# A decoder layer on eight cores: scaled branch kept in PSUM, last three blocks by token halves, half of a residual by TensorE, first block's product ahead of transposes

## The chip, the cores and the metric

The kernel runs on the 8 cores of one Trainium2 chip; each core computes one of the 8 batch elements, and no core waits for another. The metric is the device time in microseconds of the slowest core. The time before is the median of 3 runs: 144.08 us (143.97 to 144.33).

## What is computed

Per batch element: 512 tokens of 256 features (`x`) and 512 context tokens (`ctx_1024`), all fp32.

```python
x = _layernorm(x + linear_attention(x, ...))            # 16 heads of 16, rank-64 keys and values
x = _layernorm(x + softmax_attention(x, ctx_1024, ...)) # 16 heads of 16
x = _layernorm(x + ffn(x, ...))

def ffn(x, Wg, bg, Wi, Wo, A, B):                       # 1024 hidden features, 4 experts, rank 4
    scores = softmax(x @ Wg.T + bg)                     # the two best experts have weights w1, w2
    base = x @ Wi.T
    lora_e = (x @ A_e.T) @ B_e.T                        # per expert e
    h_e = relu(base + lora_e)
    return sum over the two best e of w_e * (h_e @ Wo.T)
```

The change touches the end of the second line (the residual and its norm) and the third line.

## The kernel before

The 512 tokens stand as 4 blocks of 128 (`j` = 0 to 3), in two halves `h` of 256. Each engine has a program of its own, written out by hand, and works through it in order; a `wait_ge` on a semaphore stops everything that stands behind it in that engine's program. There is no planner. PSUM has 8 banks of 512 fp32 columns.

**Second norm.** `project_out(c, j)` (L1251) multiplies the attention output of token block `j` with the output weights, as fp32 products of 128x256; banks MX[0] and MX[1] each take one token half. When a half is done (`wo2_done`), VectorE adds `x1b` (the residual with the bias) from SBUF into `x2` (L927), takes the statistics (`ln_stats`, L740), GpSimd computes the reciprocal root (`rsqrt_var`, L465), and the half is normalised: the first half by ScalarE (L698), the second by VectorE (L933). `keep_warm(0, 10)` puts ten matmuls that nobody reads into TensorE's program right behind the projections (L1416). `columns(h)` (L1394) transposes a normalised half into bank X2T_BANK[h]; ScalarE copies it out twice, as the rounded high part `x2T_part[0]` and as the whole `x2T` (L700 to L707); GpSimd makes the low part (L567).

**Feed-forward.** The hidden features are 8 blocks (`f` = 0 to 7) of 128. fp32 operands are split in a high and a low part, so a product is three matmuls per half of the contraction. `up(f)` (L1355) puts the base product of block `f` into bank `f % Z`, Z = 6: blocks 0 to 5 have banks at once, and blocks 6 and 7 must wait until banks 0 and 1 are free. `up_first(f)` adds the best expert's low-rank term (`z1_done`); ScalarE writes its relu to `hid` (L722, `h1_ready`); `up_second(f)` waits for that and adds the difference of the second expert's term (`z2_done`). VectorE then makes `t2` = relu of the bank times `rho_b` (w2/w1), in SBUF (L1007, `t2_ready`), and adds it to `hid` (L1010, `h_ready`). ScalarE copies the high part (`hid_high`, L714, `hid_hi`), GpSimd subtracts for the low part (L574, `hid_lo`); these parts have 3 buffers (HID), each free again when `down` of three blocks earlier is done (`down_done`). For block 7 VectorE makes both parts (L1015, L1017). `down(f, js)` (L1378) multiplies the parts with the output weights, 12 matmuls for all four token blocks, and accumulates in banks 6 and 7 over all `f`.

ScalarE's loop (L720) runs relu of block `f`, then `hid_high(f - 2)`. TensorE's loop (L1453) runs, for each `f`: `up_first(f + 2)`, `up_second(f)`, `up(f + 4)` if that is block 6 or 7, `down(f - 4)`. Behind the loop stand `down(4)` and `down(5)`, and then `down(6)` and `down(7)` for the first token half and for the second (L1461 to L1465).

**Tail.** When a token half of the output is complete (`y_done`), VectorE scales it by `w1` and adds `x2` (L1023), takes the statistics, and the half is normalised as above and stored (L429).

Of the kernel before, what the change touches and what calls it, by code (L numbers as in the profile page):

```python
# [14 lines left out]
ALU = mybir.AluOpType  # L15
ACT = mybir.ActivationFunctionType
# [53 lines left out]
def decoder_layer(nc, d):  # L70
# [28 lines left out]
    with ExitStack() as ctx:  # L99
# [106 lines left out]
        dlS = sb("dlS", [P, T], BF16)  # L206
        hid_part = [sb(f"hid_part{i}", [P, HID, T], F32R) for i in range(2)]

        x2T, t2 = attT, O
        rho_b = att[:, 0:T // D, :].rearrange("p j n -> p (j n)")  # L210
        hid = prob[:, :, :, :].rearrange("p u j t -> p (u j) t")
        fin = x1
# [71 lines left out]
        dl_done, dl_ready, rho_done, rho_ready = sem("dl_done"), sem("dl_ready"), sem("rho_done"), sem("rho_ready")  # L284
        z1_done, h1_ready, z2_done = sem("z1_done"), sem("h1_ready"), sem("z2_done")
        t2_ready, h_ready, y_done = sem("t2_ready"), sem("h_ready"), sem("y_done")
        last_hi, last_lo = sem("last_hi"), sem("last_lo")
        res_3 = sem("res_3")

        X2T_BANK = (OB, MX[1])  # L290
# [292 lines left out]
        def _(act):  # L583
# [110 lines left out]


            act.wait_ge(shift_ready[1], 1)
            for j in range(NT // 2):
                nc.scalar.activation(x2[:, j, :], x2[:, j, :], ACT.Identity, bias=shift[1][:, j:j + 1],  # L698
                                     scale=rstd[1][:, j:j + 1]).then_inc(x2_act, 1)
            for h in range(2):  # L700
                act.wait_ge(x2T_done, h + 1)
                columns = ps[:, X2T_BANK[h], :].rearrange("p (c t) -> p c t", c=C)
# [17 lines left out]
            for f in range(FC):  # L720
                act.wait_ge(z1_done, f + 1)
                nc.scalar.activation(hid[:, f, :], ps[:, f % Z, :], ACT.Relu).then_inc(h1_ready, 1)  # L722
                if f >= 2:
                    hid_high(f - 2)
            hid_high(FC - 2)

            act.wait_ge(shift_ready[2], 1)
            for j in range(NT // 2):
# [5 lines left out]
        def _(dve):  # L734
# [5 lines left out]
            def ln_stats(k, src, h):  # L740
                for j in (2 * h, 2 * h + 1):
                    nc.vector.bn_stats(stats[k][:, j, :], src[:, j, :]).then_inc(st_ready[k], 1)  # L742
                dve.wait_ge(st_ready[k], 2 * (h + 1))
                for j in (2 * h, 2 * h + 1):
                    nc.vector.bn_aggr(mv[k][:, j, :], stats[k][:, j, :]).then_inc(mv_ready[k], 1)
                dve.wait_ge(mv_ready[k], 2 * (h + 1))
                js = slice(2 * h, 2 * h + 2)
                nc.vector.tensor_scalar(vareps[k][:, js], mv[k][:, js, 1], LN_EPS, None, ALU.add)\  # L748
                    .then_inc(ve_ready[k], 1)
                nc.vector.tensor_scalar(nmean[k][:, js], mv[k][:, js, 0], -1.0, None, ALU.mult)\  # L750
                    .then_inc(nmean_ready[k], 1)
# [170 lines left out]
                normalise(NG - 1, LAST_BANK[h], slice(2 * h, 2 * h + 2), NG + h, last_att2)  # L922

            dve.wait_ge(x1b_ready, 1)
            for h in range(2):
                dve.wait_ge(wo2_done, h + 1)
                nc.vector.tensor_tensor(x2[:, 2 * h:2 * h + 2, :], ps[:, MX[h], :].rearrange("p (a n) -> p a n", a=2),  # L927
                                        x1b[:, 2 * h:2 * h + 2, :], ALU.add).then_inc(res_2, 1)
                dve.wait_ge(res_2, h + 1)
                ln_stats(1, x2, h)  # L930
            dve.wait_ge(rstd_ready[1], 2)
            for j in range(NT // 2, NT):
                nc.vector.tensor_scalar(x2[:, j, :], x2[:, j, :], mv[1][:, j, 0:1], rstd[1][:, j:j + 1], ALU.subtract,  # L933
                                        ALU.mult).then_inc(x2_dve, 1)


            made = [0]
# [66 lines left out]
            dve.wait_ge(rho_ready, 1)  # L1004
            for f in range(FC):
                dve.wait_ge(z2_done, f + 1)
                nc.vector.scalar_tensor_tensor(t2[:, f % 2, :], ps[:, f % Z, :], 0.0, rho_b, ALU.max, ALU.mult)\  # L1007
                    .then_inc(t2_ready, 1)
                dve.wait_ge(t2_ready, f + 1)
                nc.vector.tensor_tensor(hid[:, f, :], hid[:, f, :], t2[:, f % 2, :], ALU.add).then_inc(h_ready, 1)  # L1010

            last = FC - 1
            dve.wait_ge(h_ready, FC)
            dve.wait_ge(down_done, last - HID + 1)
            nc.vector.tensor_copy(hid_part[0][:, last % HID, :], hid[:, last, :]).then_inc(last_hi, 1)  # L1015
            dve.wait_ge(last_hi, 1)
            nc.vector.tensor_tensor(hid_part[1][:, last % HID, :], hid[:, last, :],  # L1017
                                    hid_part[0][:, last % HID, :].bitcast(F32), ALU.subtract).then_inc(last_lo, 1)

# [14 lines left out]
        def _(pe):  # L1034
# [216 lines left out]
            def project_out(c, j):  # L1251
# [6 lines left out]
                if c == C - 1 and a == 1:  # L1258
                    ins.then_inc(wo2_done, 1)

            def last_out_rows(h):

                pe.wait_ge(last_o, h + 1)
                for t in (2 * h, 2 * h + 1):
                    last = nc.tensor.transpose(ps[:, LAST_BANK[h], chunk(t)], O[:, (NG - 1) % 2, chunk(t)], ident[:, :])
                last.then_inc(last_oT, 1)
# [77 lines left out]
            last_att2_columns(1)  # L1344
            for j in range(NT // 2):
                project_out(1, j)
            project_out(0, 3)
            for j in range(NT // 2, NT):
                project_out(1, j)

# [4 lines left out]
            def up(f, halves=(0, 1), parts=(0, 1, 2)):  # L1355

                if f >= Z:
                    pe.wait_ge(t2_ready, f - Z + 1)
                ts = slice(halves[0] * T // 2, (halves[-1] + 1) * T // 2)
                for n in parts:  # L1360
                    a, w = PARTS[n]
                    for c in range(C):
                        nc.tensor.matmul(ps[:, f % Z, ts], w_i_part[w][:, c * F + f * P:c * F + (f + 1) * P],  # L1363
                                         x2T_part[a][:, c, ts], start=(n == 0 and c == 0 and halves[0] == 0), stop=False,
                                         skip_group_check=True)
# [12 lines left out]
            def down(f, js=range(NT)):  # L1378
                for n, (a, w) in enumerate(PARTS):
                    if n == 0:  # L1380
                        pe.wait_ge(*((hid_hi, f + 1) if f < FC - 1 else (last_hi, 1)))
                    if n == 2:
                        pe.wait_ge(*((hid_lo, f + 1) if f < FC - 1 else (last_lo, 1)))
                    for j in js:
                        last = nc.tensor.matmul(ps[:, Z + j // 2, (j % 2) * D:(j % 2 + 1) * D],  # L1385
                                                hid_part[a][:, f % HID, chunk(j)], w_out_part[w][:, f * D:(f + 1) * D],
                                                start=(f == 0 and n == 0 and j % 2 == 0), stop=(f == FC - 1 and n == 2),
                                                skip_group_check=True)
# [4 lines left out]

            def columns(h):  # L1394

                pe.wait_ge((x2_act, x2_dve)[h], NT // 2)
                for a in range(2):
                    for c in range(C):
                        at = c * T // 2 + a * P
# [16 lines left out]
            keep_warm(0, 10)  # L1416
            columns(0)
            keep_warm(0, 2)
            columns(1)
            pe.wait_ge(x2T_hi, 1)  # L1420
            for f in range(2):
                up(f, (0,), (0, 1))
            gate(0)
            gate(1)
            up(2, (0,), (0, 1))
# [27 lines left out]
            for f in range(FC):  # L1453
                if f + 2 < FC:
                    up_first(f + 2)
                up_second(f)
                if Z <= f + 4 < FC:
                    up(f + 4)
                if f >= DOWN_LAG:
                    down(f - DOWN_LAG)  # L1460
            for f in range(FC - DOWN_LAG, FC - 2):  # L1461
                down(f)
            for js in ((0, 1), (2, 3)):
                for f in range(FC - 2, FC):
                    down(f, js)  # L1465


# [41 lines left out]
```

## Time and profile before

| | us |
|---|---|
| profiled execution, device time | 143.97 |
| its span, slowest of 8 cores (140.5 to 141.8) | 141.8 |
| TensorE busy | 128.2 (90%) |
| VectorE busy | 99.2 (70%) |
| ScalarE busy | 73.0 (51%) |
| GpSimd busy | 64.3 (45%) |
| median of the 3 runs | 144.08 |

The device time is 2.2 us above the span of the slowest core, the time ahead of the first and behind the last instruction that the profile shows. Busy shares are averages over stages with different limits. Starts are in us from the begin of the span; PE is TensorE, PEld its weight loads, DVE VectorE, ACT ScalarE, POOL GpSimd. The ends of matmuls are modelled, so the distance from one start to the next says more on TensorE's pace than the duration of one.

### The profile page before, as it was taken

To read this page: it belongs to the slowest core of one execution; us is meant where nothing else is said; L and a number is where in the kernel's file an instruction comes from. 1 tells how busy PE (TensorE), PEld (TensorE's weight loads), DVE (VectorE), ACT (ScalarE), POOL (GpSimd) and SP (SyncE) were. 2 spreads that over 40 slices of the span, in tenths; PEclk is the share of its full clock that TensorE was granted. 3 is DMA by queue.
4 is the path that set the end of the run, shared out by engine and by line. 5 is a ranking of instruction groups with operands and counts; after the bars stand their busy time and mean duration, and the time that the engine had idled before them with its cause. 6 is when DMAs were issued, how large, how long until landed. Compare 5 with 4: busy or idle time off the path is not lost.

```text
span 141.8 us, 2171 instructions; the slowest of 8 cores (140.5 to 141.8 us)
## 1 busy us (share of the span) xinstructions
PE 128.2 (90%) x748; PEld 68.9 (49%) x748; DVE 99.2 (70%) x229; ACT 73.0 (51%) x110; POOL 64.3 (45%) x103
## 2 busy tenths in 40 slices
PE   6999999988899999999999999999979989999900
PEld 2234676755436433322332223326549954799900
DVE  2004576976898998989898974582843939999782
ACT  3017604163267789797779776844073026663030
POOL 6899491544709624256570600000245001999230
PEclk9999999999999999999999999999999999999996
DMA  4549940232232321992000000000000000000003
GB/s 123 156 145 227 299 136 0 74 106 82 96 111 99 107 103 27 295 306 34 0 5 0 0 0 0 5 0 0 0 0 5 2 0 0 0 5 0 0 0 148
DMA packets 8968, 9.55 MB, mean 67 GB/s; under 512 B 2237, under 2 KB 7613, under 8 KB 8958
## 3 DMA queue, kind: packets, MB, share of 16 engines
q1 hardware_dynamic: 8526, 9.09, 21.4%
q10 hardware_dynamic: 432, 0.33, 1.0%
q8 instruction: 6, 0.10, 0.3%
q14 instruction: 4, 0.03, 0.1%
HBM read 5.94 MB, written 0.52 MB: 46 GB/s over the span
## 4 chain that ended last, share of the span: by engine, by line
PE 70%; DVE 18%; ACT 5%; issue 3%; POOL 2%; POOLq 1%; DVEq 0%
PE ps L1232 10%; PE ps L1191 8%; PE ps L1363 8%; PE ps L1220 8%; DVE nm L830 7%; PE ps L1385 7%; PE ps L1059 5%; PE ps L1038 3%; PE ps L1044 2%; PE ps L1075 2%; DVE stats L742 2%; PE ps L1126 2%; PE ps L1256 2%; PE ps L1132 2%; PE ps L1375 2%
## 5 line engine op out<-in xcount | busy, mean ns | idle before, releaser
L830 DVE TENSOR_REDUCE nm<-ps 128x1 f32<-128x512 f32 x64 | 40.7, 685 | 5.1 <-PE ps L1191 5.1
L679 ACT ACTIVATE prob<-ps 128x1024 f32<-128x1024 f32 x32 | 32.1, 1022 | 8.8 <-PE ps L1220 8.3
L1191 PE MATMUL ps<-KS,QS 96*128 96x512 bf16 x64 | 21.9, 381 | 1.9 <-ACT QS L596 1.0
L1220 PE MATMUL ps<-QS,KS 99*128 99x512 bf16 x64 | 18.8, 380 | 0.0
L574 POOL TENSOR_TENSOR hid_part<-prob,hid_part 128x512 fp32r<-128x512 f32 x7 | 11.9, 1737 | 11.5 <-ACT hid_part L596 11.5
L1232 PE MATMUL ps<-prob,V 128*32 128x512 f32 x128 | 16.8, 604 | 0.0
L1191 PEld LDWEIGHTS ps<-KS,QS 96*128 96x128 bf16 x64 | 6.1, 96 | 18.3 <-DVE nm L830 12.0
L468 POOL TENSOR_TENSOR rstd<-vareps,half 128x2 f32<-128x2 f32 x4 | 2.8, 695 | 26.0 <-DVE vareps L748 25.9
L1385 PE MATMUL ps<-w_out_part,hid_part 128*128 128x256 f32 x96 | 12.5, 289 | 0.0
L1363 PE MATMUL ps<-x2T_part,w_i_part 128*128 128x256 f32 (+1 forms) x72 | 12.5, 327 | 0.0
L1385 PEld LDWEIGHTS ps<-w_out_part,hid_part 128*128 128x128 f32 x96 | 12.0, 189 | 0.3
L596 ACT ACTIVATE QS<-ps 3x512 bf16<-3x512 bf16 (+1 forms) x18 | 10.6, 587 | 2.7 <-PE ps L1155 1.8
L1059 PE MATMUL ps<-warm 128*128 128x512 bf16 x32 | 10.1, 450 | 1.2 <-DVE warm L735 1.2
L1363 PEld LDWEIGHTS ps<-x2T_part,w_i_part 128*128 128x128 f32 x72 | 10.2, 190 | 1.2 <-issue 0.2
L764 DVE SCALAR_TENSOR_TENSOR qT<-qexp,qT 128x512 f32<-128x512 f32 x2 | 1.4, 685 | 10.6 <-ACT qexp L601 10.6
L1220 PEld LDWEIGHTS ps<-QS,KS 99*128 99x128 bf16 x64 | 5.6, 98 | 6.2 <-issue 2.6
L1010 DVE TENSOR_TENSOR prob<-prob,O 128x512 f32<-128x512 f32 x8 | 7.8, 972 | 0.3
L526 POOL CAST nm_part<-nm 128x8 bf16<-128x8 f32 x6 | 1.1, 191 | 14.3 <-DVE nm L830 14.3
L596 ACT ACTIVATE hid_part<-prob 128x512 fp32r<-128x512 f32 x7 | 4.4, 633 | 4.9 <-PE ps L1385 3.1
L458 POOL MEMSET KS<- 3x8192 bf16 x1 | 6.9, 6919 | 0.1
L596 ACT ACTIVATE attT<-ps 128x512 f32<-128x512 f32 (+1 forms) x6 | 2.9, 490 | 7.3 <-PE ps L1104 5.5
L1059 PEld LDWEIGHTS ps<-warm 128*128 128x128 bf16 x32 | 3.4, 111 | 6.4 <-issue 3.2
(192 smaller groups left out, 212.0 us busy)
## 6 DMA issues: line engine op xcount, KB each, us to landing
KS<-k_part SPq DMA_DIRECT2D x24, 64.0 KB, 2.6
QS<-q_part SPq DMA_DIRECT2D x18, 64.0 KB, 2.6
w_i<-in_ffn_WiT SPq DMA_DIRECT2D x1, 1024.0 KB, 6.8
w_out<-in_ffn_WoT SPq DMA_DIRECT2D x1, 1024.0 KB, 10.3
xT<-in_xT SPq DMA_DIRECT2D x2, 256.0 KB, 4.4
ctxT<-in_ctxT SPq DMA_DIRECT2D x1, 512.0 KB, 4.9
x<-in_x SPq DMA_DIRECT2D x1, 512.0 KB, 8.3
out<-x SPq DMA_DIRECT2D x2, 256.0 KB, 2.1
```

The lines of the kernel that those rows point to most:

```text
L458: step(nc.gpsimd.memset(KS[ROWS:MROWS, :, :], 1.0))
L574: nc.gpsimd.tensor_tensor(hid_part[1][:, f % HID, :], hid[:, f, :], hid_part[0][:, f % HID, :].bitcast(F32), ALU.subtract).then_inc(hid_lo, 1)
L596: return nc.scalar.activation(dst, src, ACT.Copy)
L679: nc.scalar.activation(prob[:, u % PROBS, 2 * i:2 * i + 2, :], ps[:, SC[p % 2]:SC[p % 2] + 2, :], ACT.Exp, scale=SCALE).then_inc(exp_done, 1)
L830: nc.vector.reduce_max(nm[:, g % 2, t, j:j + 1], ps[:, RING_BANK["max", n], :], AX_X, negate=True)\
L1010: nc.vector.tensor_tensor(hid[:, f, :], hid[:, f, :], t2[:, f % 2, :], ALU.add).then_inc(h_ready, 1)
L1059: nc.tensor.matmul(ps[:, bank, :], warm[:, 0:P], warm[:, :], start=True, stop=True)
L1191: nc.tensor.matmul(ps[:, bank, :], QS[0:ROWS, slot(g, j), chunk(t)], KS[0:ROWS, slot(g, j), :], start=True, stop=True).then_inc(mx_done, 1)
L1220: last = nc.tensor.matmul(ps[:, SC[p % 2] + a, :], KS[0:MROWS, head, chunk(kt)], QS[0:MROWS, head, :], start=True, stop=True)
L1232: last = nc.tensor.matmul(ps[32 * j:32 * j + 32, VALUE_BANK[g], :], V[:, kt, GH * g + j, :], prob[:, u % PROBS, j, :], start=(kt == 0), st ...
L1363: nc.tensor.matmul(ps[:, f % Z, ts], w_i_part[w][:, c * F + f * P:c * F + (f + 1) * P], x2T_part[a][:, c, ts], start=(n == 0 and c == 0 an ...
L1385: last = nc.tensor.matmul(ps[:, Z + j // 2, (j % 2) * D:(j % 2 + 1) * D], hid_part[a][:, f % HID, chunk(j)], w_out_part[w][:, f * D:(f + 1 ...
```

## The change

Six edits in one diff.

- `t2` is no longer a tile in SBUF: VectorE writes the scaled relu over its own input in PSUM, and adds it to `hid` from there. The bank is free only after the addition, so `up(6)` and `up(7)` wait for `h_ready` in place of `t2_ready`, and stand one step later in TensorE's loop (`f + 3` for `f + 4`).
- The high part of block 7 is copied by ScalarE like the others (`hid_high(FC - 1)`), no longer by VectorE.
- `down(5)` joins `down(6)` and `down(7)` in the order by token halves.
- The residual of token blocks 2 and 3 is added by TensorE: `residual_2(j)` multiplies `x1b` with the identity into bank MX[1]. VectorE takes the statistics of these blocks from PSUM and normalises them from there.
- Of the first half ScalarE normalises block 0 alone, VectorE block 1; `columns(0)` waits for both.
- `up(0)` of the first half (its two matmuls with the high part of x2, for each half of the contraction) stands ahead of `columns(1)` in TensorE's program.

```diff
 # ScalarE
             act.wait_ge(shift_ready[1], 1)
-            for j in range(NT // 2):
-                nc.scalar.activation(x2[:, j, :], x2[:, j, :], ACT.Identity, bias=shift[1][:, j:j + 1],
-                                     scale=rstd[1][:, j:j + 1]).then_inc(x2_act, 1)
+            nc.scalar.activation(x2[:, 0, :], x2[:, 0, :], ACT.Identity, bias=shift[1][:, 0:1],
+                                 scale=rstd[1][:, 0:1]).then_inc(x2_act, 1)
...
             hid_high(FC - 2)
+            hid_high(FC - 1)
 # VectorE
-            for h in range(2):
-                dve.wait_ge(wo2_done, h + 1)
-                nc.vector.tensor_tensor(x2[:, 2 * h:2 * h + 2, :], ps[:, MX[h], :].rearrange("p (a n) -> p a n", a=2),
-                                        x1b[:, 2 * h:2 * h + 2, :], ALU.add).then_inc(res_2, 1)
-                dve.wait_ge(res_2, h + 1)
-                ln_stats(1, x2, h)
+            dve.wait_ge(wo2_done, 1)
+            nc.vector.tensor_tensor(x2[:, 0:2, :], ps[:, MX[0], :].rearrange("p (a n) -> p a n", a=2), x1b[:, 0:2, :],
+                                    ALU.add).then_inc(res_2, 1)
+            dve.wait_ge(res_2, 1)
+            ln_stats(1, x2, 0)
+            def norm_2(j, src):
+                nc.vector.tensor_scalar(x2[:, j, :], src, mv[1][:, j, 0:1], rstd[1][:, j:j + 1], ALU.subtract,
+                                        ALU.mult).then_inc(x2_dve, 1)
+            dve.wait_ge(wo2_done, 2)
+            for j in (2, 3):
+                nc.vector.bn_stats(stats[1][:, j, :], ps[:, MX[1], (j - 2) * D:(j - 1) * D]).then_inc(st_ready[1], 1)
+            dve.wait_ge(rstd_ready[1], 1)
+            norm_2(1, x2[:, 1, :])
+            ln_finish(1, 1)
             dve.wait_ge(rstd_ready[1], 2)
-            for j in range(NT // 2, NT):
-                nc.vector.tensor_scalar(x2[:, j, :], x2[:, j, :], mv[1][:, j, 0:1], rstd[1][:, j:j + 1], ALU.subtract,
-                                        ALU.mult).then_inc(x2_dve, 1)
+            for j in (2, 3):
+                norm_2(j, ps[:, MX[1], (j - 2) * D:(j - 1) * D])
...
-                nc.vector.scalar_tensor_tensor(t2[:, f % 2, :], ps[:, f % Z, :], 0.0, rho_b, ALU.max, ALU.mult)\
+                nc.vector.scalar_tensor_tensor(ps[:, f % Z, :], ps[:, f % Z, :], 0.0, rho_b, ALU.max, ALU.mult)\
                     .then_inc(t2_ready, 1)
                 dve.wait_ge(t2_ready, f + 1)
-                nc.vector.tensor_tensor(hid[:, f, :], hid[:, f, :], t2[:, f % 2, :], ALU.add).then_inc(h_ready, 1)
+                nc.vector.tensor_tensor(hid[:, f, :], ps[:, f % Z, :], hid[:, f, :], ALU.add).then_inc(h_ready, 1)
             last = FC - 1
-            dve.wait_ge(h_ready, FC)
-            dve.wait_ge(down_done, last - HID + 1)
-            nc.vector.tensor_copy(hid_part[0][:, last % HID, :], hid[:, last, :]).then_inc(last_hi, 1)
-            dve.wait_ge(last_hi, 1)
+            dve.wait_ge(hid_hi, FC)
 # TensorE
+            def residual_2(j):
+                a = j % 2
+                nc.tensor.matmul(ps[:, MX[1], a * D:(a + 1) * D], ident[:, :], x1b[:, j, :], start=False, stop=False,
+                                 skip_group_check=True)
...
             for j in range(NT // 2):
                 project_out(1, j)
+            pe.wait_ge(x1b_ready, 1)
+            residual_2(2)
             project_out(0, 3)
+            residual_2(3)
             for j in range(NT // 2, NT):
                 project_out(1, j)
...
                 if f >= Z:
-                    pe.wait_ge(t2_ready, f - Z + 1)
+                    pe.wait_ge(h_ready, f - Z + 1)
...
-                pe.wait_ge((x2_act, x2_dve)[h], NT // 2)
+                if h == 0:
+                    pe.wait_ge(x2_act, 1)
+                pe.wait_ge(x2_dve, 1 + 2 * h)
...
             keep_warm(0, 10)
             columns(0)
             keep_warm(0, 2)
+            pe.wait_ge(x2T_hi, 1)
+            up(0, (0,), (0, 1))
             columns(1)
-            pe.wait_ge(x2T_hi, 1)
-            for f in range(2):
-                up(f, (0,), (0, 1))
+            up(1, (0,), (0, 1))
             gate(0)
             gate(1)
...
                 up_second(f)
-                if Z <= f + 4 < FC:
-                    up(f + 4)
+                if Z <= f + 3 < FC:
+                    up(f + 3)
                 if f >= DOWN_LAG:
                     down(f - DOWN_LAG)
-            for f in range(FC - DOWN_LAG, FC - 2):
+            for f in range(FC - DOWN_LAG, FC - 3):
                 down(f)
             for js in ((0, 1), (2, 3)):
-                for f in range(FC - 2, FC):
+                for f in range(FC - 3, FC):
                     down(f, js)
```

`ln_finish` is the second part of `ln_stats`, from its wait for the statistics on. `last_hi` falls away, and `down(7)` waits for `hid_hi` like the other blocks.

## Rows read from the trace of the kernel before

**Rows 1.** The page's summary of the chain that ended last, by engine
```profile
PE 70%; DVE 18%; ACT 5%; issue 3%; POOL 2%; POOLq 1%; DVEq 0%
```

**Rows 2.** The chain in order of time: start us, us, what
```profile
120.82 1.38 PE ps L1363 x6
...
127.83 5.71 PE ps L1385 x48
```

**Rows 3.** Timeline of TensorE around blocks 2 and 3: start, us, [idle before <-releaser]
```profile
118.28 0.39 PE L1375 MATMUL ps<-dlS,lora_k 96*128 96x512 bf16 x1
118.55 1.66 PE L1363 MATMUL ps<-x2T_part,w_i_part 128*128 128x512 f32 x6
120.43 0.10 PEld L1375 LDWEIGHTS ps<-dlS,lora_k 96*128 96x128 bf16 x1 [0.28 <-ACT prob L722]
```

**Rows 4.** Timeline of VectorE and ScalarE, block 0 to the relu of block 3
```profile
117.81 0.69 DVE L1007 SCALAR_TENSOR_TENSOR O<-ps,att 128x512 f32<-128x512 f32 x1 [0.25 <-PE ps L1375]
118.53 0.69 DVE L1010 TENSOR_TENSOR prob<-prob,O 128x512 f32<-128x512 f32 x1
119.26 0.63 ACT L596 ACTIVATE hid_part<-prob 128x512 fp32r<-128x512 f32 x1 [1.03 <-DVE prob L1010]
119.80 0.58 ACT L722 ACTIVATE prob<-ps 128x512 f32<-128x512 f32 x1
```

**Rows 5.** By line (min/median/max or mean ns), and timeline of VectorE, blocks 3 and 4
```profile
L1010 DVE TENSOR_TENSOR prob<-prob,O x8: 691/1063/1072, 118.5 to 129.7; 128x512 f32<-128x512 f32 x8
L574 POOL TENSOR_TENSOR hid_part<-prob,hid_part x7: 1732/1737/1743, 120.0 to 130.2; 128x512 fp32r<-128x512 f32 x7
L567 POOL TENSOR_TENSOR x2T_part<-attT,x2T_part x2: 1281/1284/1287, 105.9 to 107.2; 128x512 fp32r<-128x512 f32 x2
122.17 0.68 DVE L1007 SCALAR_TENSOR_TENSOR O<-ps,att 128x512 f32<-128x512 f32 x1
123.87 0.68 DVE L1007 SCALAR_TENSOR_TENSOR O<-ps,att 128x512 f32<-128x512 f32 x1
```

**Rows 6.** Timeline of VectorE, last block and both token halves of the closing norm
```profile
130.79 1.40 DVE L1015 CAST hid_part<-prob 128x512 fp32r<-128x512 f32 x1
132.23 0.69 DVE L1017 TENSOR_TENSOR hid_part<-prob,hid_part 128x512 fp32r<-128x512 f32 x1
133.56 0.88 DVE L1023 SCALAR_TENSOR_TENSOR x<-ps,w,x 128x256 f32<-128x256 f32 x2 [0.64 <-PE ps L1385]
...
135.69 0.87 DVE L1023 SCALAR_TENSOR_TENSOR x<-ps,w,x 128x256 f32<-128x256 f32 x2
```

**Rows 7.** Timeline, from the output projection to the first products
```profile
98.57 2.41 PE L1256 MATMUL ps<-w_o,attT 128*128 128x256 f32 x10
...
100.81 2.32 PE L1059 MATMUL ps<-warm 128*128 128x512 bf16 x10
...
101.73 0.68 DVE L927 TENSOR_TENSOR x<-ps,x1b 128x512 f32<-128x512 f32 x1
...
102.91 1.09 ACT L698 ACTIVATE x<-x,shift,rstd 128x256 f32<-128x256 f32 x2 [3.75 <-POOL shift L472]
...
104.05 0.66 PE L1400 MATMUL ps<-ident,x 128*128 128x128 f32 x4 [0.91 <-ACT x L698]
...
104.74 0.60 ACT L596 ACTIVATE x2T_part<-ps 128x512 fp32r<-128x512 f32 x1 [0.75 <-PE ps L1400]
...
105.28 0.66 PE L1400 MATMUL ps<-ident,x 128*128 128x128 f32 x4
...
105.70 1.19 PE L1363 MATMUL ps<-x2T_part,w_i_part 128*128 128x256 f32 x8
...
106.82 0.66 PE L1409 MATMUL ps<-attT,w_ga 128*32 128x128 f32 x16
107.41 0.74 PE L1363 MATMUL ps<-x2T_part,w_i_part 128*128 128x256 f32 x4
```

**Rows 8.** Busy us of each engine by stretch, then the granted clock, DMA share, GB/s
```profile
133.56:139.40 5.84, 1.39 (x12) 1.18 (x10) 4.87 (x18) 1.09 (x2) 1.57 (x3) 1.00 0.09 36
```

More of the change, by code:

```diff
@@ L207, in decoder_layer @@
         hid_part = [sb(f"hid_part{i}", [P, HID, T], F32R) for i in range(2)]
-        x2T, t2 = attT, O
+        x2T = attT
         rho_b = att[:, 0:T // D, :].rearrange("p j n -> p (j n)")
@@ L286, in decoder_layer @@
         t2_ready, h_ready, y_done = sem("t2_ready"), sem("h_ready"), sem("y_done")
-        last_hi, last_lo = sem("last_hi"), sem("last_lo")
+        last_lo = sem("last_lo")
         res_3 = sem("res_3")
@@ L742, in ln_stats, with ln_finish @@
                     nc.vector.bn_stats(stats[k][:, j, :], src[:, j, :]).then_inc(st_ready[k], 1)
+                ln_finish(k, h)
+            def ln_finish(k, h):
                 dve.wait_ge(st_ready[k], 2 * (h + 1))
@@ L1380, in down @@
                     if n == 0:
-                        pe.wait_ge(*((hid_hi, f + 1) if f < FC - 1 else (last_hi, 1)))
+                        pe.wait_ge(hid_hi, f + 1)
                     if n == 2:
```

## The prediction

> **What bounds the kernel now.** I read the page's summary of the chain that ended last first: TensorE carries 70% of it [rows 1], so only what changes TensorE's stream, or what it waits for, can move the end. The chain in order of time then shows the feed-forward loop: from 120.82 us on, every piece is TensorE, and the last piece, 48 matmuls of L1385, runs at 5.71/48 = 0.119 us each, 1.43 for the twelve of one block [rows 2]. So TensorE has no gap between 120.8 us and the end of that piece at 133.54 us. VectorE looks as loaded, but its work comes early enough. Behind the loop the bound changes: the closing norm starts at 133.56 on the first token half and reaches the second half at 135.69, 2.13 us later [rows 6], paced by VectorE alone, while TensorE was done with that half 12 x 0.119 = 1.43 us after the first.
>
> I number the blocks f = 0 to 7, and call `up_first(f)` uf(f), `up_second(f)` us(f).
>
> **Loop, placement of `up(6)` and `up(7)`.** This is the largest term. Before, the order on TensorE is us(2), up(6), uf(5), us(3), up(7). us(2) starts at 118.28, up(6) fills 118.55 to 120.2, and us(3) starts at 120.43, released by ScalarE [rows 3]. ScalarE could not release it sooner: its queue is in program order, and between the relu of block 2 and that of block 3 stands `hid_high(0)`, which waits for VectorE's two operations on block 0. VectorE does these at 117.81 (0.69) and 118.53 (0.69); ScalarE's `hid_high(0)` runs at 119.26 (0.63), the relu of block 3 at 119.80 (0.58), and us(3) follows at 120.43 [rows 3, 4]. None of these steps gets earlier: both VectorE operations on block 0 were already 0.69.
> After, the order is us(2), uf(5), us(3), up(6), and up(7) behind us(4). us(3) still starts at 120.43, and everything that used to fill the wait now stands behind it in an in-order queue. uf(5) starts one step behind us(2), about 118.5, and ends its slot of 0.23 at 118.8, so TensorE idles some 1.6 us. What is lost is one `up`: the piece from 120.82 shows it at 1.38 [rows 2]. So **+1.38**, since nothing behind it in TensorE's stream had a gap to absorb this.
> The new wait of up(6) on `h_ready` instead of `t2_ready` costs nothing there: block 0's addition is done at 119.22.
>
> **Loop, VectorE and GpSimd.** The addition of two SBUF operands (L1010) took 0.691 at least and 1.063 in the median: 0.69 while GpSimd is idle, 1.06 while L574 runs. L574 took 1737 ns, where the same size of subtraction at L567, beside which VectorE was mostly idle, took 1284. L1007, with one operand in PSUM and one in SBUF, stayed at 0.68 in the midst of it [rows 5]. After the change the addition has the form of L927 (PSUM and SBUF to SBUF, 0.68 [rows 7]); so I take 0.69 for it and 1.29 for L574. VectorE's block, 1.70 from 122.17 to 123.87 [rows 5], falls by 0.37, six times: 2.2 us less. The closing cast of 1.40 [rows 6] becomes ScalarE's copy of 0.63 [rows 4]. All this lies beside TensorE's gapless stream and is worth nothing by itself.
> "SBUF — State Buffer" of the Trainium skill, section "Who interferes with whom", says that a VectorE instruction with two SBUF inputs contends with a GpSimd one that reads SBUF, and one with at most one SBUF input does not. The rows agree on who contends; its summary of rules has the later one block until the first is through, where the rows show both stretched by about 0.4. By that page, too, the change would free 0.37 per block of VectorE.
> The first operation now writes PSUM. No row has VectorE writing there. I bound it by 0.1 us below (ScalarE's reads differ by 0.05 between 0.58 and 0.63 [rows 4]) and by +0.37 above (the stretch in rows 5), and take 0.69, as its inputs are unchanged. Only block 0's stands on the path to us(3).
>
> **Loop, token halves.** y of the first half now comes after blocks 5 to 7 of that half, not after all of 5: six matmuls of 0.119 fewer ahead of it, **-0.71**, if the last block's parts are there. Worked from the new stream (slots: 0.23 for uf and us, 1.38 for up, 1.43 for down): up(6) ends 122.04, up(7) 123.88, down(0) 125.30, us(5) 125.76, down(1) 127.2, down(2) 128.8, us(7) 129.1, down(3) 130.5, down(4) 131.9. Its last record lands about 132.1; ScalarE's `hid_high(7)` waits for it, 132.2 to 132.8; VectorE's subtraction takes 0.69 [rows 6], to 133.5. down(7) needs the low part for its last two records of the half, the first of which would start 17 x 0.119 behind down(4)'s last, 133.8. So 0.2 us is left. GpSimd's part of block 6 follows down(3): 131.5 to 132.8 at 1.29, needed at 133.1; at 1737 ns it would be 0.14 late. That is the upper end of this term. The other waits have half a microsecond or more: us(4) needs the relu of block 4 by 122.3; block 1 is added 1.33 after block 0, at 120.55, and 0.63 and 0.58 of ScalarE behind that give 121.8.
>
> Together the loop moves the first y by +1.38 - 0.71 = **+0.67**.
>
> **Tail.** The second y comes 18 x 0.119 = 2.14 us after the first, and VectorE needs 2.13 for the first half [rows 6]: 0.0, at most +0.1.
>
> **Second norm and first products.** VectorE loses the 0.68 addition of the second half [rows 7]. TensorE gains two fp32 identity products of 128x256, two records each: ten such records took 2.41 [rows 7], and one lasts about 0.39 by itself, as at 118.28 [rows 3], so (2.41 - 0.39)/9 = 0.22 apiece, 0.9 in all. They stand ahead of the second half's last projections, so VectorE gets that half at about 102.0. Before, its addition ran from 101.73 to 102.41; the statistics start 0.4 earlier, and the one block that VectorE now normalises in between takes at most that back. So the data for `columns(1)` are ready no later than before, 105.28 [rows 7]. The identity products also push the ten `keep_warm` matmuls (from 100.81, 2.32 long, so (2.32 - 0.39)/9 = 0.21 apiece [rows 7]): the next instruction can start at 100.81 + 10 x 0.214 + 0.9 = 103.85. ScalarE, which now normalises one block of two from 102.91 on, is done by 103.5, so `columns(0)` starts at 103.85, only 0.2 ahead of 104.05 [rows 7]. Its ScalarE copy starts 0.69 later (104.05 to 104.74 before), at 104.54, and takes 0.60: with 0.04 for the release up(0) starts at 105.18. Half of the eight records at 105.70 to 106.82 makes 0.56: `columns(1)` goes at 105.74, half a microsecond after its data. Its copy ends 0.69 + 0.60 later, 107.03, and the second half of the gate products starts at 107.07; with half of the gate's 0.59 (106.82 to 107.41) TensorE reaches up(2) at 107.37, against 107.41 before [rows 7]. So **0.0**: the step from the norm to the first products gets shorter for VectorE, and the time is spent behind `keep_warm` and in a wait for the copy. Bounds: -0.3 if `columns(0)` starts when ScalarE is done (103.5) and the gate wait goes with it; +0.3 if both copies and the gate slip by an issue gap such as 0.2.
>
> **Sum.** +0.67 + 0.0 + 0.0 = +0.7. The profiled execution took 143.97 (span 141.8 and 2.2 around it): 144.7. The median of the runs shown is 144.08, so on that it is 144.8. A measurement here tells about 0.3%, 0.43 us, from no change.
>
> **Rivals.**
> 1. *No stall at us(3)*, the other side. If the release of us(3) came by 118.8, TensorE's work would be the same, the first y 0.71 earlier, the second y unchanged at 134.97; VectorE would reach the second half at 134.99, not 135.69: -0.70, 143.3. It decides at a stall of 0.67: below that the change gains. For it: VectorE, without a gap from 117.81 to 132.92, loses 2.2 + 1.4 = 3.6 us of work [rows 4 to 6]. Against it: the chain to us(3) holds one operation each of block 0 that were never stretched [rows 4]. 0.11.
> 2. *The front pays*: `columns(0)` at 103.5 and the gate with it, -0.3: 144.4, within 0.3%. Against it: ten `keep_warm` matmuls in one in-order queue. 0.20.
> 3. *The clock falls* in the new 1.6 us of idle time, slower: each microsecond of matmuls at 1.2 GHz costs a second one; three of them make 147.7. Against it: the granted clock was 1.00 over 133.56 to 139.40, though TensorE was busy for 1.39 us of it [rows 8]. "TensorE: Matmul & The Clock Gate" of the Trainium skill, part 1, says that an idle engine falls back to half rate; by that rule this gap could trigger it, and the row speaks against it. 0.05.
>
> **How the numbers follow.** Forecast, 0.64: of it 0.58 is over 0.43 us slower and 0.06 within. Rival 2: 0.17 within, 0.03 slower. Rival 1: 0.11 faster. Rival 3: 0.05 slower. Sums: faster 0.11, same 0.23, slower 0.66. Range: the low end of the forecast's bounds is 0.67 - 0.1 - 0.3 = +0.3, the high end 0.67 + 0.37 + 0.3 + 0.1 = +1.4, 145.4; toward rival 1 I go to 143.6.
>
> **What would show it.** Right: TensorE idle from about 118.8 until us(3), us(3) released by ScalarE, then gapless to the first y; L1010 at 0.69 and L574 near 1.3; `columns(0)` directly behind `keep_warm`. Wrong: TensorE busy between us(2) and us(3), a new gap at the last block's low part, L1007 far from 0.69, or the clock below 1.00 ahead of the tail.

## The result, and the profile after

The changed kernel takes 145.63 us (145.49 to 145.70, 4 runs); the kernel before, on the same chip, 144.03 (143.79 to 144.33). The ratio is 1.0116, with a 95% interval of 1.0099 to 1.0132: 1.6 us slower. The forecast was +0.7 and the top of its range 145.4. The direction was right, the size was not. Some executions, of the kernel before too, run in a slower state (most near 160 us, with cores at a granted clock near 0.82); every median, ratio and count here leaves them out.

The page's summary of the chain that ended last still belongs to TensorE, as in [rows 1], and the row of granted clock (40 slices of the span, in tenths of full clock) has a dip that the kernel before did not have. First the row of before, then that of the changed kernel (core 3) and its summary:

```profile
PEclk9999999999999999999999999999999999999996
...
PEclk9999999999999999999999999999999998799996
...
PE 72%; DVE 15%; ACT 6%; issue 3%; POOL 1%; POOLq 1%; DVEq 0%
```

The dip is not on every core. Span and mean granted clock by core of the profiled execution (145.70 us):

```profile
core 0: 143.0 us, clock 0.989
core 1: 143.6 us, clock 0.978
core 2: 142.1 us, clock 0.989
core 3: 143.4 us, clock 0.979
core 4: 142.5 us, clock 0.987
core 5: 142.5 us, clock 0.989
core 6: 142.1 us, clock 0.989
core 7: 143.6 us, clock 0.979
```

Cores 1, 3 and 7 have the lower mean. Cores differ among themselves in the attention part, so I measured each stage from a start to a start on the same core; within one kernel these distances agree to some 0.03 us on all cores, but for the dip and for the last stage, which takes 6.13 to 6.40 from core to core. "First projection" is the first of the last ten records of L1256 (98.57 in [rows 7]; 97.83 after), "first y" and "second y" are the starts of VectorE's two scalings [rows 6].

| stage, us | before | after, core 0 | after, core 1 | forecast |
|---|---|---|---|---|
| first projection to uf(0) | 17.65 | 17.89 | 17.89 | 0.0 |
| uf(0) to us(3) | 4.21 | 4.22 | 4.21 | 0.0 |
| uf(0) to first y | 17.34 | 18.00 | 19.61 | +0.67 |
| first y to second y | 2.13 | 2.13 | 2.14 | 0.0 |
| second y to end | 6.14 | 6.15 | 6.17 | 0.0 |

So three things are to be explained: +0.24 in the front, +0.66 in the loop on every core, and another +1.61 on three cores.

Timeline of core 1 (start, duration, [idle before <-releaser]), TensorE, VectorE and ScalarE around the wait; it answers to [rows 3, 4]:

```profile
117.77 0.39 PE L1393 MATMUL ps<-dlS,lora_k 96*128 96x512 bf16 x1
118.00 0.38 PE L1387 MATMUL ps<-lowS,lora_k 96*128 96x512 bf16 x1
118.04 0.69 DVE L1022 TENSOR_TENSOR prob<-ps,prob 128x512 f32<-128x512 f32 x1
118.76 0.63 ACT L596 ACTIVATE hid_part<-prob 128x512 fp32r<-128x512 f32 x1 [1.04 <-DVE prob L1022]
119.30 0.58 ACT L721 ACTIVATE prob<-ps 128x512 f32<-128x512 f32 x1
119.93 0.39 PE L1393 MATMUL ps<-dlS,lora_k 96*128 96x512 bf16 x1 [1.55 <-ACT prob L721]
119.97 2.75 PE L1381 MATMUL ps<-x2T_part,w_i_part 128*128 128x512 f32 x6
123.04 2.10 PE L1381 MATMUL ps<-x2T_part,w_i_part 128*128 128x512 f32 x6
```

us(2) starts at 117.77, uf(5) at 118.00, and then TensorE waits 1.55 us for ScalarE's relu of block 3. That is the wait that the prediction described, with its releaser. up(6) behind it takes 2.75 us here; on core 0 it takes 1.72. Busy time of the engines by stretch (PE, PEld, DVE, ACT, POOL, then granted clock, DMA share, GB/s), core 0 and then core 1, shows why:

```profile
119.00:121.00 2.00, 0.45 (x4) 0.11 (x2) 1.97 (x4) 1.11 (x2) 0.57 (x1) 1.00 0.00 0
121.00:123.00 2.00, 2.00 (x10) 1.41 (x10) 1.93 (x5) 1.74 (x4) 1.95 (x2) 1.00 0.00 0
```

```profile
119.00:121.00 2.00, 1.07 (x4) 0.91 (x5) 1.93 (x4) 1.78 (x4) 1.48 (x2) 0.85 0.00 0
121.00:123.00 2.00, 2.00 (x7) 1.01 (x6) 1.69 (x3) 1.33 (x3) 1.95 (x2) 0.50 0.00 0
123.00:125.00 2.00, 2.00 (x9) 1.60 (x8) 1.33 (x2) 0.00 (x0) 0.41 (x1) 0.80 0.00 0
```

Both cores had the same wait. Core 0 kept 1.00 (2.4 GHz); core 1 stood at 0.50 (1.2 GHz) from about 120.4 to 123.8, an estimate from the means of these stretches, and lost 1.61 us of TensorE's work in it.

The metric is the slowest core, so it does not pay all of the 1.61. By estimate, cores 1, 3 and 7 would have ended near 142.0 without the dip and core 0, at 143.0, would have set the time: the clock cost this execution about 0.6 of its 1.7 us.

### The profile page after: what moved, and what is told of

It is laid out like the page before. It is cut to its first block, busy times and chain, and to the rows that moved or that the text cites. A ratio compares the mean times of both kernels' runs of the same rounds, so it can differ in the third digit from the quotient of the medians.

```text
span 143.4 us, 2179 instructions; the slowest of 8 cores (142.1 to 143.6 us)
## 1 busy us (share of the span) xinstructions
PE 129.8 (91%) x752; PEld 71.0 (49%) x752; DVE 95.8 (67%) x228; ACT 73.2 (51%) x110; POOL 61.4 (43%) x103
## 4 chain that ended last, share of the span: by engine, by line
PE 72%; DVE 15%; ACT 6%; issue 3%; POOL 1%; POOLq 1%; DVEq 0%
PE ps L1241 10%; PE ps L1381 9%; PE ps L1200 8%; PE ps L1229 8%; DVE nm L833 7%; PE ps L1403 6%; PE ps L1068 6%; PE ps L1265 3%; PE ps L1047 3%; PE ps L1084 2%; PE ps L1053 2%; PE ps L1135 2%; PE ps L1141 2%; PE ps L1393 1%; ACT QS L596 1%
## 5 line engine op out<-in xcount | busy, mean ns | idle before, releaser
L574 POOL TENSOR_TENSOR hid_part<-prob,hid_part 128x512 fp32r<-128x512 f32 x7 | 9.0, 1286 | 16.7 <-ACT hid_part L596 16.6
L1381 PE MATMUL ps<-x2T_part,w_i_part 128*128 128x256 f32 (+1 forms) x72 | 14.2, 351 | 0.3 <-ACT x2T_part L596 0.3
L1381 PEld LDWEIGHTS ps<-x2T_part,w_i_part 128*128 128x128 f32 x72 | 11.2, 202 | 2.3 <-ACT x2T_part L596 0.7
L596 ACT ACTIVATE hid_part<-prob 128x512 fp32r<-128x512 f32 x8 | 5.1, 632 | 8.7 <-PE ps L1403 4.9
L1019 DVE SCALAR_TENSOR_TENSOR ps<-ps,att 128x512 f32<-128x512 f32 x8 | 5.6, 695 | 3.6 <-PE ps L1393 3.6
```

Of the source, the lines that this page charges most:

```text
L574: nc.gpsimd.tensor_tensor(hid_part[1][:, f % HID, :], hid[:, f, :], hid_part[0][:, f % HID, :].bitcast(F32), ALU.subtract).then_inc(hid_lo, 1)
L596: return nc.scalar.activation(dst, src, ACT.Copy)
L1019: nc.vector.scalar_tensor_tensor(ps[:, f % Z, :], ps[:, f % Z, :], 0.0, rho_b, ALU.max, ALU.mult)\
```

## Experiments

All ratios are to the kernel before, run on the same chips in turn, with 95% intervals.

### up_f4: the old place of up(6) and up(7)

```diff
-                if Z <= f + 3 < FC:
-                    up(f + 3)
+                if Z <= f + 4 < FC:
+                    up(f + 4)
```

> The changed kernel with one thing undone: up(6) and up(7) stand where they stood before (f + 4), still waiting for h_ready. Theory: the place of up(6) is what makes TensorE wait 1.9 us ahead of us(3), and that idle time is also what lets the granted clock fall to half on some cores. Then TensorE waits only about 0.8 us for block 0's addition ahead of up(6), us(3) comes 0.46 us later than before, measured from the first up_first, the first y is 0.46 - 0.71 = 0.25 us earlier than before, the clock stays at 1.00 on all cores, and with 0.24 for the norm and first products the time is about 144.0, as before. Rival: the clock falls through something else in the change (less matmul work at another place, the identity products, the tail by halves): then it is seen at half on some cores here too, and the time stays above 145.

Measured: 0.9999 (0.998 to 1.0018). The 1.6 us are gone, and the clock stays at full level in all 12 executions. But the place is no longer a good one: up(6) now waits for the addition (`h_ready`), which is later than `t2_ready` was. us(3) comes 4.79 us behind uf(0), in place of 4.21: 0.58 later, where 0.46 was expected. TensorE's timeline, core 7:

```profile
118.61 0.39 PE L1393 MATMUL ps<-dlS,lora_k 96*128 96x512 bf16 x1
...
119.62 1.65 PE L1381 MATMUL ps<-x2T_part,w_i_part 128*128 128x512 f32 x6 [0.61 <-DVE prob L1022]
```

So of the 0.7 that token halves gain, 0.58 goes into this wait, and the front takes what is left.

### gap_filled: the wait stays, TensorE runs in it

```diff
                     up_first(f + 2)
+                if f == 3:
+                    keep_warm(7, 6)
                 up_second(f)
```

Six matmuls that nobody reads stand in the wait; nothing else moves.

> The changed kernel with six keep_warm matmuls (bf16, 512 columns, into bank 7, which nobody reads at that time) between up_first(5) and up_second(3), so that TensorE works through the wait; the order and the wait stay. Theory: the idle time alone lets the clock fall; filled, the clock stays at 1.00 on all cores, us(3) comes at the same time, and what is left is the loop's +0.66 and 0.24 at the norm: 144.9. Rival: the cores whose clock fell are not what sets the time, or the clock falls anyway: 145.6 as the changed kernel.

Measured: 1.0051 (1.0037 to 1.0064), median 145.01. Core 1:

```profile
119.03 0.38 PE L1387 MATMUL ps<-lowS,lora_k 96*128 96x512 bf16 x1
119.25 1.46 PE L1068 MATMUL ps<-warm 128*128 128x512 bf16 x6
120.96 0.39 PE L1393 MATMUL ps<-dlS,lora_k 96*128 96x512 bf16 x1 [0.26 <-ACT prob L721]
121.00 1.73 PE L1381 MATMUL ps<-x2T_part,w_i_part 128*128 128x512 f32 x6
```

us(3) is no sooner (4.21 behind uf(0), as before and after), uf(0) to first y is 18.01 on all cores, and no core's clock falls ahead of the tail. This separates the two costs. With the wait but without the clock the kernel is 0.74 us slower (0.53 to 0.92 by the interval; its stages add up to 0.91). The rest is the clock's, as the slowest core feels it: 0.9 (1.0116 less 1.0051, times 144), or 0.6 by the second set of executions of the changed kernel (after_again, 1.0093).

### before_f3: the place alone

```diff
-                if Z <= f + 4 < FC:
-                    up(f + 4)
+                if Z <= f + 3 < FC:
+                    up(f + 3)
```

This is the kernel before with that one edit.

> The kernel before with one part of the change alone: up(6) and up(7) stand one step later (f + 3); t2 stays in SBUF and t2_ready releases the banks. Theory: the place alone makes the wait. us(3) starts 4.21 us behind the first up_first, as before, with nothing ahead of it since us(2) but uf(5), and everything behind it comes one up (1.38 us) later: 145.5, and above 146.5 where the clock falls on a core. Rival: the wait comes with the release by h_ready or the work in PSUM: then there is no wait here and the time is 144.1.

Measured: 1.0131 (1.0092 to 1.0169). Cores 0 and 1 of one execution:

```profile
120.50 0.39 PE L1375 MATMUL ps<-dlS,lora_k 96*128 96x512 bf16 x1 [1.54 <-ACT prob L722]
120.54 1.74 PE L1363 MATMUL ps<-x2T_part,w_i_part 128*128 128x512 f32 x6
```

```profile
119.86 0.39 PE L1375 MATMUL ps<-dlS,lora_k 96*128 96x512 bf16 x1 [1.54 <-ACT prob L722]
119.89 2.76 PE L1363 MATMUL ps<-x2T_part,w_i_part 128*128 128x512 f32 x6
```

uf(0) to first y is 18.72 on cores with full clock: +1.38, the predicted term to the hundredth. On core 1 it is 20.32, another 1.60. The place alone, without any other edit, brings both the wait and the fall of the clock.

### relu_first: ScalarE's order instead of TensorE's

```diff
                 nc.scalar.activation(hid[:, f, :], ps[:, f % Z, :], ACT.Relu).then_inc(h1_ready, 1)
-                if f >= 2:
-                    hid_high(f - 2)
+                if f >= 3:
+                    hid_high(f - 3)
+            hid_high(FC - 3)
             hid_high(FC - 2)
```

The changed kernel, with ScalarE's copy of the high part one step later, so that the relu of block 3 no longer stands behind it.

> The changed kernel with ScalarE's hid_high one block later (lag 3 for 2), so that the relu of block 3 stands ahead of hid_high(0). Theory: us(3) waits only because the relu that it needs stands behind hid_high(0) in ScalarE's program. Then us(3) follows us(2) within 0.6 us, TensorE waits only some 0.3 us for block 0's addition ahead of up(6), the clock stays at 1.00, the loop is 0.71 shorter than before, and with 0.24 at the norm the time is 143.5, 0.5 below the kernel before. Rival: us(3) waits for something else, as VectorE's work or the bank: then nothing changes, 145.6.

Measured: 0.997 (0.9952 to 0.9989), median 143.84. TensorE on core 2:

```profile
119.00 0.39 PE L1394 MATMUL ps<-dlS,lora_k 96*128 96x512 bf16 x1
119.22 0.38 PE L1388 MATMUL ps<-lowS,lora_k 96*128 96x512 bf16 x1
119.49 0.39 PE L1394 MATMUL ps<-dlS,lora_k 96*128 96x512 bf16 x1
120.00 1.66 PE L1382 MATMUL ps<-x2T_part,w_i_part 128*128 128x512 f32 x6
```

us(3) follows us(2) by 0.49 in place of 2.15. So it was ScalarE's program order that made the wait. uf(0) to first y is 16.75, 0.59 less than before: the 0.70 of the token halves (below) less some 0.1, as up(6) now waits 0.28 (120.00 against 119.49 plus a slot of 0.23) where us(3) waited about 0.15 in the kernel before.

### front_undone: norm and first products as before

```diff
-            pe.wait_ge(x1b_ready, 1)
-            residual_2(2)
             project_out(0, 3)
-            residual_2(3)
...
+            columns(1)
             pe.wait_ge(x2T_hi, 1)
-            up(0, (0,), (0, 1))
-            columns(1)
-            up(1, (0,), (0, 1))
+            for f in range(2):
+                up(f, (0,), (0, 1))
```

VectorE's residual and normalising and ScalarE's two blocks are back as well; the loop is the changed one.

> The changed kernel with the second norm and the first products as before: the residual added by VectorE alone, both blocks of the first half normalised by ScalarE, columns(1) ahead of up(0). Theory: this part of the change costs about 0.24 us, as the profiles show from the first of the last projections to the first up_first (17.65 before, 17.89 after): 145.4, or 0.2 below the changed kernel. Rival: the part is a gain that the longer loop hides: then this is slower than the changed kernel, 145.9.

Measured: 1.0057 (1.0034 to 1.008), lower than expected. The first projection to uf(0) is 17.65 again, so the front had cost its 0.24. But the clock fell in only 2 of 8 executions, where I had expected it in most, and those two are the slowest (145.59 and 145.82; the others 144.57 to 145.05).

### after_again: the changed kernel once more, on another chip

> The changed kernel once more, unchanged, beside the others of this call. Theory: the wait ahead of us(3) lets the clock fall on some of the eight cores in most executions, and the slowest core is one of them: a mean clock near 0.979 on one or more cores (others 0.986 to 0.991) in most runs, 145.6 in the median, and the runs without such a core near 144.9, 0.24 + 0.66 above before. Rival: its first four runs were a draw of chance, and the clock falls as seldom as in the kernel with the norm undone, where two of eight runs had such cores: then the median is about 145.1.

Measured: 1.0093 (1.0035 to 1.0151), from three executions: 144.84 with full clock on all cores, 145.12 and 146.31 with one core fallen. So the clock's share differs from one execution to the next even for the same program.

### relu_front, relu_gate, relu_order: what the front costs

All three are relu_first with one thing more: relu_front undoes the front (the edit of front_undone); relu_order has `columns(1)` ahead of `up(0)` again, but keeps the residual on TensorE; relu_gate keeps all of the front and moves the gate behind up(2):

```diff
             up(1, (0,), (0, 1))
+            up(2, (0,), (0, 1))
             gate(0)
             gate(1)
-            up(2, (0,), (0, 1))
+            up(3, (0,), (0, 1))
             pe.wait_ge(gate_copied, 1)
             nc.tensor.transpose(ps[:, 7, 0:P], gateS[:, :], ident[:, :]).then_inc(gateT_done, 1)
-            up(3, (0,), (0, 1))
```

> ScalarE's hid_high one block later (as in relu_first) and the second norm and first products as before the change. Theory: the two effects add: 0.24 below relu_first, that is 0.7 below the kernel before, 143.5, all of it the six matmuls that the token halves take from ahead of the first y. Rival: the norm part is no loss, then it equals relu_first (0.997 of before).

> relu_first with columns(1) ahead of up(0) as before the change; the identity products and the divided norm stay. Theory: columns(1) has its data half a microsecond before it starts in the changed kernel, so in front of up(0) it goes at 6.63 us behind the first of the last ten projection records (6.71 before the change), and both gate products run together: the first up_first comes 17.57 behind that record (17.66 before, 17.89 in the changed kernel), 0.3 below relu_first. Rival: the identity products ahead of keep_warm are the loss, then it stays near 17.89.

> relu_first with the two gate products behind up(2) instead of up(1), so that both halves of x2T are there when the first starts, and the transpose of the gate behind up(3). Theory: the norm part loses its 0.24 where the first gate product starts alone and the second waits for ScalarE's copy and runs alone (sixteen records take 0.74 from first to last, 0.38 before); run together and with up(2) ahead, TensorE has no gap: 0.4 below relu_first, 0.8 to 0.9 below the kernel before, 143.3. Rival: the loss lies in the four records of the identity products ahead of keep_warm; then this gains nothing over relu_first.

Measured: relu_front 0.9958 (0.9938 to 0.9977), relu_order 0.996 (0.9942 to 0.9977), relu_gate 0.9951 (0.9912 to 0.9991). From the first projection to uf(0): 17.65, 17.58 and 17.54, against 17.89 of the changed kernel. What went wrong in the front is in its timeline (changed kernel, core 1; it answers to [rows 7]):

```profile
103.10 0.60 PE L1420 MATMUL ps<-ident,x 128*128 128x128 f32 x4
...
104.39 0.74 PE L1381 MATMUL ps<-x2T_part,w_i_part 128*128 128x256 f32 x4 [0.26 <-ACT x2T_part L596]
104.96 0.60 PE L1420 MATMUL ps<-ident,x 128*128 128x128 f32 x4
...
105.60 0.60 ACT L596 ACTIVATE attT<-ps 128x512 f32<-128x512 f32 x1 [0.78 <-PE ps L1420]
105.96 1.01 PE L1429 MATMUL ps<-attT,w_ga 128*32 128x128 f32 x16
...
106.90 0.73 PE L1381 MATMUL ps<-x2T_part,w_i_part 128*128 128x256 f32 x4
```

The gate products take the slot from 105.96 to 106.90, 0.94; before they took 106.82 to 107.41, 0.59 [rows 7]. Their second half may not start before the copy that ends at 106.20, so the first half runs alone. In relu_gate the copy is done by then, and the slot is 0.59 again (core 3, at full clock):

```profile
105.91 1.19 PE L1382 MATMUL ps<-x2T_part,w_i_part 128*128 128x256 f32 x8
107.03 0.66 PE L1430 MATMUL ps<-attT,w_ga 128*32 128x128 f32 x16
107.62 0.74 PE L1382 MATMUL ps<-x2T_part,w_i_part 128*128 128x256 f32 x4
```

With the gate behind up(2) the new front is worth 0.11; with the order of before it is worth 0.07; as the change has it, it costs 0.24. relu_gate has the lowest ratio here, 0.5% below the kernel before, with the loop of relu_first; its interval, from three executions, overlaps with those of relu_front and relu_order, so the three are not told apart.

### relu_halves and relu_t2: two parts of the loop undone

relu_halves is relu_first with `down(5)` ahead of the order by halves again (`FC - 2` in both ranges). relu_t2 is relu_first with `t2` in SBUF as before:

```diff
-        x2T = attT
+        x2T, t2 = attT, O
...
-                nc.vector.scalar_tensor_tensor(ps[:, f % Z, :], ps[:, f % Z, :], 0.0, rho_b, ALU.max, ALU.mult)\
+                nc.vector.scalar_tensor_tensor(t2[:, f % 2, :], ps[:, f % Z, :], 0.0, rho_b, ALU.max, ALU.mult)\
...
-                    pe.wait_ge(h_ready, f - Z + 1)
+                    pe.wait_ge(t2_ready, f - Z + 1)
```

> relu_first with down(5) whole again, so that only blocks 6 and 7 go by token halves. Theory: the six matmuls of 0.119 stand ahead of the first y again, and the closing norm is paced by VectorE either way: 0.7 above relu_first, 144.4 where the kernel before is 144.1. Rival: TensorE's last matmul sets the end of the second half, so the halves are worth less: equal to relu_first.

> relu_first with t2 back in SBUF and the banks released by t2_ready. Theory: the addition of two SBUF operands takes 1.06 beside GpSimd and stretches GpSimd's subtraction to 1.74; its seven, back to back, end about 15.4 to 15.7 us behind the first up_first, while down(6) of the first token half, now 0.71 earlier, needs the last at 15.2: TensorE waits there, and with the 0.25 that the earlier release of the banks gives back the time is 0.1 to 0.2 above relu_first. Rival: GpSimd is in time, and keeping the branch in PSUM only costs: no such wait, 0.25 below relu_first.

Measured: relu_halves 1.0026 (1.0012 to 1.004), uf(0) to first y 17.45, so the halves are worth 0.70. relu_t2 0.9997 (0.9981 to 1.0012), uf(0) to first y 17.01, 0.26 more than relu_first. GpSimd's part of the last blocks is late there, as [rows 5] said it would be with `t2` in SBUF; by line (min/median/max ns) and TensorE's timeline, core 3:

```profile
L574 POOL TENSOR_TENSOR hid_part<-prob,hid_part x7: 1729/1744/1752, 120.3 to 130.5; 128x512 fp32r<-128x512 f32 x7
...
128.74 3.13 PE L1404 MATMUL ps<-w_out_part,hid_part 128*128 128x256 f32 x25
132.29 3.36 PE L1404 MATMUL ps<-w_out_part,hid_part 128*128 128x256 f32 x26 [0.42 <-POOL hid_part L574]
```

So `t2` in PSUM is what lets the order by halves run without a gap.

### The stages add up

Stage differences to the kernel before, on cores at full clock, against the measured ratio times 144.1:

| kernel | front | uf(0) to first y | sum | measured |
|---|---|---|---|---|
| gap_filled | +0.24 | +0.67 | +0.91 | +0.74 |
| up_f4 | +0.24 | -0.14 | +0.10 | -0.01 |
| relu_first | +0.24 | -0.59 | -0.35 | -0.43 |
| relu_halves | +0.24 | +0.11 | +0.35 | +0.37 |
| relu_t2 | +0.24 | -0.33 | -0.09 | -0.04 |
| relu_front | 0.00 | -0.59 | -0.59 | -0.61 |
| relu_order | -0.07 | -0.59 | -0.66 | -0.58 |
| relu_gate | -0.11 | -0.59 | -0.70 | -0.71 |

In these eight kernels, where the clock does not fall, two distances read from one profile give the time to 0.2 us.

## Why the prediction was right and wrong

**Right: the place of up(6) and up(7), +1.38.** before_f3 shows +1.38. The wait, its length (1.55 against 1.6), its releaser and the reason (ScalarE's program order) are as described, and relu_first shows that ScalarE's order is the cause: with it changed the wait is gone.

**Right: token halves, -0.71.** relu_halves gives 0.70. The closing 60 matmuls of the changed kernel run without a gap for 7.47 us (129.95 on core 1), so the last parts are in time; the 0.2 us of room held.

**Right: VectorE, GpSimd and the tail.** By line (min/median/max ns, core 1), to compare with [rows 5], and the closing matmuls:

```profile
L1022 DVE TENSOR_TENSOR prob<-ps,prob x8: 690/691/692, 118.0 to 131.1; 128x512 f32<-128x512 f32 x8
L574 POOL TENSOR_TENSOR hid_part<-prob,hid_part x7: 1272/1287/1297, 119.5 to 132.5; 128x512 fp32r<-128x512 f32 x7
L1019 DVE SCALAR_TENSOR_TENSOR ps<-ps,att x8: 689/699/700, 117.3 to 130.3; 128x512 f32<-128x512 f32 x8
...
129.95 7.47 PE L1403 MATMUL ps<-w_out_part,hid_part 128*128 128x256 f32 x60
```

The addition went from 1063 to 691 ns and L574 from 1737 to 1287, as taken (0.69 and 1.29). The operation that now writes PSUM, for which no row stood, takes 0.70, at the value taken. The second y comes 2.14 behind the first, by VectorE's pace.

**Wrong: "The clock falls", 0.05 and 147.7.** This is the step that decided. I ruled it out by one row: clock 1.00 over 133.56 to 139.40 on one core [rows 8]. That row stops too early. The stretch behind it, on the same core 4 of the same execution, is at half clock:

```profile
139.40:141.80 2.40, 0.00 (x0) 0.00 (x0) 0.00 (x0) 0.00 (x0) 0.00 (x0) 0.53 0.34 131
```

On core 7, whose last matmul ended at 134.23, the clock fell sooner:

```profile
135.00:137.00 2.00, 0.00 (x0) 0.00 (x0) 1.90 (x8) 0.86 (x2) 0.88 (x2) 1.00 0.00 0
137.00:138.00 1.00, 0.00 (x0) 0.00 (x0) 0.27 (x3) 0.23 (x1) 0.69 (x1) 0.55 0.00 0
```

Between 139 and 140 us the mean clock is below 1.00 on all eight cores of that execution (0.50 to 0.92). What differs is when it falls: by an estimate from the means above, 2.9 us behind the last matmul's end on core 7, and 4.6 us on core 4, where that end stands at 134.95. So the trace of before did not speak against a fall; it held one on every core, in the idle tail, and a metric that takes the slowest of eight needs all eight read to their end. "TensorE: Matmul & The Clock Gate" of the Trainium skill, part 1, says that an idle engine falls back to half rate. The tail of before agrees on all eight cores; the wait of 1.55 us in the changed kernel brought 0.50 on three of eight, and not on the five others with the same idle time. I had named the rule and set it aside.

The price was mis-sized too. I took three microseconds of matmuls at half rate, so +3. The granted clock was low for some 3.4 us, in which about half of the work gets done: 1.61 lost on the cores that fell, and 0.6 to 0.9 of that in the metric, because those were not the cores that were slowest anyway.

**Wrong: the front, 0.0.** It is +0.24, within the bound of +0.3, and for one term of the sum. The steps up to it came as worked out: from the first projection, `columns(0)` at 5.27 (5.28 forecast), up(0) at 6.56 (6.61), `columns(1)` at 7.13 (7.17). The prediction let "half of the gate's 0.59" remain behind the copy. From the end of that copy at 106.20 to up(2) at 106.90 it is 0.70, not the 0.34 forecast (107.03 to 107.37). Half as many records do not take half the time: first start to last start, the 16 take 0.38 when both halves go together (they start four by four within 0.03 us; the kernel gives each of the four token blocks 32 columns of its own), and 0.74 when the first half goes alone, two by two with a similar step of some 0.11. Where both halves run together again, in relu_order and relu_gate, the 0.24 is gone. "TensorE: Matmul & The Clock Gate" of the Trainium skill, part 3, has such small products run concurrently in different tiles of the array. These rows agree; what the change did was to halve how many there were to run at once.

**In sum.** Forecast +0.67 in the loop and 0.0 in the front. Measured at full clock +0.66 and +0.24; gap_filled, which has both and no fall, took 1.0051, or 144.8 on the forecast's scale. That this is the forecast's own figure is luck: it holds the 0.24 that was not forecast, and lies 0.17 below its stages. Had the front alone been wrong, the time would have stood within the range; the clock put it 0.2 us beyond.

**What stays open.** Which cores fall is not settled. With the unfilled wait the clock fell in 6 of 7 executions of the changed kernel (9 of 56 cores), 2 of 3 of before_f3 (2 of 24) and only 2 of 8 of front_undone (4 of 64), whose loop is the changed one. In the kernels without this wait, or with it filled, it fell in none of 68 executions. (Falls are counted by a core's mean clock: 0.976 to 0.980 with one, 0.984 or more in those 68.) That the idle time is needed is shown; what else must meet it is not. Its place in the span does not decide alone: in the profiled execution the wait stands at 118.38 to 119.93 on core 1, which fell, and at 118.39 to 119.93 on core 2, which did not. Why the clock fell less often in front_undone was not tried; it also ran on another chip than the repeat.

## What to carry to other kernels

Before you move a step in an in-order queue, ask which wait it was filling: moved behind the wait, it costs its own length, and if the wait comes from another engine's order, that order is the thing to change. Ahead of ruling out a fall of TensorE's clock in a new idle stretch, read the granted clock on every core to its end, and price it on the core that ends last. Small products that share the array are priced by their steps, not by their count: parting a group does not part its time.

## What was not expected of the hardware

- The clock fell after the idle time was over: on core 1 matmuls had resumed at 119.93 and the fall, by the estimate above, came near 120.4, 0.5 us later. Five cores with the same wait kept 2.4 GHz.
- VectorE's normalising of 256 columns takes longer from PSUM than from SBUF. Groups by form of the changed kernel (busy us, mean ns of one | idle before):

```profile
L935 DVE TENSOR_SCALAR x<-ps,mv,rstd 128x256 f32<-128x256 f32 x2 | 1.0, 540 | 0.7 <-POOL rstd L468 0.7
...
L935 DVE TENSOR_SCALAR x<-x,mv,rstd 128x256 f32<-128x256 f32 x1 | 0.4, 411 | 0.0
```

  540 against 411 ns: 0.13 us for each block that takes its input from PSUM. "VectorE: DVE Perf Modes" of the Trainium skill, section "Why PSUM operands drop a tier", has fp32 work lose its faster mode with any PSUM operand, and these rows agree. It lay beside TensorE's path here, since `columns(1)` waited behind up(0).
